# First attention: values projected straight into token rows, with the turned inputs as weights

**Profile.** One profiled execution on the slowest core, in us unless ns is written; L12 is line 12 of the kernel. 1 busy time (PEld: TensorE's weight loads), 2 busy tenths in 40 slices (PEclk: granted clock), 3 DMA queues, 4 the chain that ended last, 5 costly groups with the idle time before them and its releaser, 6 DMA issues.

```text
span 217.9 us, 4694 instructions; the slowest of 8 cores (215.3 to 217.9 us)
## 1 busy us (share of the span) xinstructions
PE 200.5 (92%) x1776; PEld 128.0 (59%) x1776; DVE 136.3 (63%) x297; ACT 124.1 (57%) x218; POOL 100.8 (46%) x149
## 2 busy tenths in 40 slices
PE   6889999999989889989889999999999999999994
PEld 6655554243443344538866757567767676576883
DVE  3698999648987766305648646474655748345851
ACT  2238969576776748872666655353535555445080
POOL 7262853999940002911620092744536281911270
PEclk9999999579999999999999999999999999999999
DMA  6999500000010000000000002443526161600001
GB/s 130 288 241 291 207 8 0 5 0 0 0 39 0 3 0 3 0 5 5 0 0 0 3 0 19 32 31 20 34 17 42 12 42 10 45 1 3 2 2 48
DMA packets 8933, 8.64 MB, mean 40 GB/s; under 512 B 1104, under 2 KB 7248, under 8 KB 8784
## 3 DMA queue, kind: packets, MB, share of 16 engines
q1 hardware_dynamic: 8912, 8.35, 22.6%
HBM read 6.31 MB, written 0.26 MB: 30 GB/s over the span
## 4 chain that ended last, share of the span: by engine, by line
PE 41%; issue 19%; POOL 18%; DVE 9%; ACT 7%; DMA 3%; SPq 1%; ACTq 0%; POOLq 0%; DVEq 0%
POOL a_probs L609 7%; POOL a_probs L601 6%; PE bank L734 5%; PE bank L790 5%; PE bank L780 4%; POOL a_probs L593 4%; DMA x_all<-in_x_all 3%; PE bank L869 2%; ACT a_probs L1214 2%; PE bank L982 2%; PE bank L724 2%; PE bank L676 2%; DVE a_neg_max L1434 2%; PE bank L1019 1%; PE bank L892 1%
## 5 line engine op out<-in xcount | busy, mean ns | idle before, releaser
L1434 DVE TENSOR_REDUCE a_neg_max<-bank 128x1 f32<-128x512 f32 x64 | 40.8, 685 | 10.7 <-PE bank L734 10.7
L1214 ACT ACTIVATE a_probs<-bank 128x1024 f32<-128x1024 f32 x32 | 32.5, 1026 | 15.3 <-PE bank L780 15.0
L1279 ACT ACTIVATE a_probs<-bank 128x1024 f32<-128x1024 f32 (+1 forms) x24 | 22.0, 952 | 20.7 <-PE bank L982 20.0
L593 POOL TENSOR_SCALAR_AFFINE_SELECT a_probs<-a_probs 128x256 f32<-128x256 f32 (+1 forms) x24 | 11.2, 484 | 45.6 <-ACT a_probs L1279 45.6
L564 POOL TENSOR_TENSOR f_rstd<-f_var,minus_half 128x2 f32<-128x2 f32 x8 | 5.5, 703 | 39.3 <-DVE f_var L1478 39.3
L1552 DVE TENSOR_REDUCE a_neg_max<-bank 128x2 f32<-128x768 f32 (+1 forms) x16 | 17.5, 1092 | 8.4 <-PE bank L950 8.4
L993 PE MATMUL bank<-a_probs,x_all 128*64 128x512 f32 (+3 forms) x128 | 20.8, 445 | 0.0
L790 PE MATMUL bank<-a_probs,a_v_stack 128*32 128x512 f32 x128 | 18.7, 632 | 0.8 <-ACT a_probs L1214 0.8
L1264 ACT ACTIVATE b_q<-bank,later_consts 128x512 fp32r<-128x512 f32 x10 | 6.9, 688 | 14.4 <-PE bank L916 14.2
L609 POOL TENSOR_TENSOR a_probs<-a_probs 128x512 f32<-128x512 f32 (+1 forms) x14 | 14.1, 1008 | 1.1
L982 PE MATMUL bank<-b_k,b_k 64*128 64x256 f32 (+2 forms) x88 | 14.0, 321 | 0.0
(11 more groups left out here) (203 smaller groups left out, 492.4 us busy)
## 6 DMA issues: line engine op xcount, KB each, us to landing
x_all<-in_x_all SPq DMA_DIRECT2D x3, 512.0 KB, 8.5
a_probs<-b_recip_den SPq DMA_DIRECT2D x48, 32.0 KB, 3.4
b_raw<-in_wqk_b SPq DMA_DIRECT2D x1, 1024.0 KB, 16.4
wide_consts<-in_wide SPq DMA_DIRECT2D x1, 704.0 KB, 11.6
x_all<-in_x_all SPq DMA_DIRECT2D x2, 256.0 KB, 2.7
fc_q<-in_fc_q SPq DMA_DIRECT2D x2, 256.0 KB, 12.0
b_raw<-in_wv_b SPq DMA_DIRECT2D x1, 512.0 KB, 11.9
b_wo<-in_wo SPq DMA_DIRECT2D x1, 512.0 KB, 12.5
```

Source lines behind the costliest of these rows:

```text
L593: last = nc.gpsimd.affine_select(out=to, in_=to, compare_op=ALU.is_ge, fill=0.0, base=0, pattern=[[0, 4 // len(blocks)], [1, P]], channel_ ...
L1214: nc.scalar.activation(PR[kt][:, a:a + HALF + 1:HALF, :], score_slot(n), ACT.Exp, scale=SCALE_A).then_inc(exp_done, 1)
L1279: nc.scalar.activation(to, src, ACT.Exp, scale=SCALE_B).then_inc(b_exp, 1)
L1434: nc.vector.tensor_reduce(NMW[g % 2][:, qt, 32 * p:32 * p + 1], pM[n % 3][:], AX.X, ALU.max, negate=True)\
```

**Starting point.**

| what | value |
|---|---|
| time, median of 3 runs | 219.1 us (218.56 to 219.35) |
| profiled execution, its own time | 219.61 us |
| its span, slowest core (core 6) | 217.9 us |
| spans of the eight cores | 215.3 to 217.9 us |
| mean granted clock, cores 0, 1, 4 | 1.000 |
| mean granted clock, cores 2, 3, 5, 7 | 0.990 to 0.992 |
| mean granted clock, core 6 | 0.984 |
| PE busy, share of the span | 200.5 us, 92% |
| DVE busy | 136.3 us, 63% |
| ACT busy | 124.1 us, 57% |
| POOL busy | 100.8 us, 46% |
| L1418, copies into the value stack | 8, median 219 ns |
| L1186 in the chain of waits of the first 60 us | twice, 0.58 us each |

**Computes.**

```python
x = L0_attn_a_x                                   # (8, 512, 128)
x = x + attn_a(layernorm(x))                      # the change is in here
x = x + ffn(layernorm(x))
x = x + attn_b(layernorm(x))
x = x + ffn(layernorm(x))

def attn_a(x):                                    # 16 heads of 8
    qkv = x @ qkv_w.T + qkv_b                     # q, k, v: (b, h, n, 8)
    q, k = rotary(q), rotary(k)
    attn = softmax(einsum('abhqd,abhkd->abhqk', q, k) * 8 ** -0.5)
    out = einsum('abhqk,bhkd->abhqd', attn, v)
    return out @ proj_w.T + proj_b
```

**Change tried.** The turned inputs XT become the weights (128 features by 128 tokens) and `wv`, now 16 columns without padding, is what moves. For each unit eight matmuls give the values with tokens on the partitions, for four tiles of tokens and two batches. DVE adds the bias, held once for each partition in 32 columns, as it writes VS. The tensor VT, its copy on ACT, the four transposes, their two semaphores and the step `turn_v` are gone. The steps of `project_v` and `values` stay where they were. The first load of constants is 15 columns wider.

```diff
-FIRST = {"wqk": 64, "wv": 32, "bqk": 1, "bv": 1, ...
+FIRST = {"wqk": 64, "wv": HL * DA, "bqk": 1, "bv": GP * DA, ...
...
-            "turn_v": {0: -14, 1: -5, 2: -1, 3: 16},
...
-                for bl in range(BPG):
-                    last = nc.tensor.matmul(pV[u][32 * bl:32 * bl + 32, :], first("wv"), XT[SET[u]][:, bl, :],
-                                            start=True, stop=True)
+                for t in range(TT):
+                    for bl in range(BPG):
+                        at = (t * BPG + bl) * HL * DA
+                        last = nc.tensor.matmul(pV[u][:, at:at + HL * DA], XT[SET[u]][:, bl, t * P:(t + 1) * P], first("wv"),
+                                                start=True, stop=True)
                 last.then_inc(v_done, 1)
-
-            def turn_v(u):
-                pe.wait_ge(vt_copied, u + 1)
-                w = BPG * 32
-                for t in range(TT):
-                    last = nc.tensor.transpose(pV[u][:, t * w:(t + 1) * w], VT[:, t * P:(t + 1) * P], IDENT[0:w, 0:w])
-                last.then_inc(v_turned, 1)
...
-                if (u := unit_at(k, "turn_v")) is not None:
-                    turn_v(u)
...
-            def copy_vt(u):
-                act.wait_ge(v_done, u + 1)
-                wait(act, v_turned, u)
-                nc.scalar.activation(VT[:], pV[u][0:BPG * 32, :], ACT.Identity, bias=first("bv")[0:BPG * 32])\
-                    .then_inc(vt_copied, 1)
...
-                if (u := unit_at(k, "project_v")) is not None:
-                    copy_vt(u)
...
             def values_a(u):
-                dve.wait_ge(v_turned, u + 1)
+                dve.wait_ge(v_done, u + 1)
                 dve.wait_ge(v_set, 2 * NG)
-                src = pV[u][:, 0:TT * BPG * 32].rearrange("p (t b c) -> p t b c", t=TT, b=BPG)[:, :, :, 0:HL * DA]
-                for bl in range(BPG):
-                    last = nc.vector.tensor_copy(VS[u][:, :, bl * HL:(bl + 1) * HL, 0:DA],
-                                                 src[:, :, bl].rearrange("p t (h d) -> p t h d", h=HL))
-                last.then_inc(v_ready, 1)
+                src = pV[u][:, 0:TT * GP * DA].rearrange("p (t h d) -> p t h d", t=TT, h=GP)
+                bias = first("bv").rearrange("p (h d) -> p h d", h=GP).unsqueeze(1).broadcast_to([P, TT, GP, DA])
+                nc.vector.tensor_tensor(VS[u][:, :, :, 0:DA], src, bias, ALU.add).then_inc(v_ready, 1)
...
-        wv = np.concatenate([w[2, own].reshape(HL * DA, D).T, np.zeros((D, 32 - HL * DA), np.float32)], 1)
-        bv = np.zeros((P // 32, 32), np.float32)
-        bv[:, 0:HL * DA] = b[2, own].reshape(-1)
+        wv = w[2, own].reshape(HL * DA, D).T
+        bv = np.broadcast_to(b[2, own].reshape(-1), (P, BPG, HL * DA))
```

More of the change, by code:

```diff
@@ L48 @@
 R = range(2)
-FIRST = {"wqk": 64, "wv": 32, "bqk": 1, "bv": 1, "mask_q": 1, "mask_k": 1, "ones_k": 1, "half": HALF, "sel_out": 36,
+FIRST = {"wqk": 64, "wv": HL * DA, "bqk": 1, "bv": GP * DA, "mask_q": 1, "mask_k": 1, "ones_k": 1, "half": HALF, "sel_out": 36,
          "ident": P, "sel_q": P, "sel_k": P, "rot": N}
@@ L184, in program @@
         PARTS0 = sb("a_rotated_parts", [P, 2, N], F32R)
-        VT = sb("a_v_turned", [BPG * 32, N], F32)
         VS = [sb(f"a_v_stack{g}", [P, TT, GP, 32], F32) for g in range(NG)]
@@ L282, in program @@
         v_ready = sem("a_v_ready")
-        vt_copied = sem("a_vt_copied")
-        v_turned = sem("a_v_turned")
         hi_done = sem("a_hi_done")
@@ L1781, in lay_out @@
         bqk = np.stack([np.broadcast_to(x.reshape(-1), (BPG, 2 * HL * DA)) for x in (b_own, b_own[:, :, turned])])
-        wv = np.concatenate([w[2, own].reshape(HL * DA, D).T, np.zeros((D, 32 - HL * DA), np.float32)], 1)
-        bv = np.zeros((P // 32, 32), np.float32)
-        bv[:, 0:HL * DA] = b[2, own].reshape(-1)
-        parts = tables | {"wqk": wqk, "wv": wv, "bqk": bqk.reshape(P, 1), "bv": bv.reshape(P, 1)}
+        wv = w[2, own].reshape(HL * DA, D).T
+        bv = np.broadcast_to(b[2, own].reshape(-1), (P, BPG, HL * DA))
+        parts = tables | {"wqk": wqk, "wv": wv, "bqk": bqk.reshape(P, 1), "bv": bv.reshape(P, GP * DA)}
         rows = {"bp": i["L0_attn_a_proj_b"], "b2": i["L0_ffn_fc2_bias"],
```

**Effect.** Run time went up by 5.5%.

The changed kernel took 231.41 us (median of 7 runs, 229.69 to 233.88), beside 219.35 us for the kernel before in the same 7 rounds. The ratio is 1.0549 with a 95% interval of 1.0505 to 1.0593: 5.5% slower, about 12 us. The profiled execution took 231.35 us, the span of its slowest core (core 6) 229.5 us, and the spans of all eight are 222.8 to 229.5 us. Medians are over all runs; ratios, and readings of single cores over several executions, leave out runs in a second, slower state, so a ratio can differ a little from that of the medians beside it.

The account below looks back on a forecast made before the run. PE and DVE were taken to bound the kernel together. About 1 us of waits saved, nearly nothing on PE or DVE, some taken by DVE's reductions, gave 0.9 us less: 218.2 us, 8 times in 10 between 216.3 and 220.3.

Parts of the forecast that it names:

- The bound: From 24 to 34 us PE (9.63 of 10 us busy) and DVE (9.15) bound together; ACT has room at 7.74.
- The removals: Four ACT copies and 16 transposes gone: about 1 us of waits saved, and 0.3 us of PE transposes a unit.
- The price of the loads: Projection of each unit, 16 instructions with 128 x 128 weight loads: estimated 1.3 us, upper bound 2.3 us, against 1.05 before.
- The prediction's own way to the other side: Loads keep 0.14 us each, projections cost 2.2 us, time about 221.5 us; slower by over 0.5% had chance 0.20.
- The clock: PE's clock, 0.79 from 34 to 50 us before: a longer low stretch was named as a risk, without a size.
- then does as much as before: PE's account per unit: 0.25 us more in the projection, 0.3 us less in transposes, so nearly nothing changes.
- a longer stretch at the lower clock: On PE, named as acting the same way as dearer loads, towards a slower kernel; no size given.
- that side of the change: DVE trades two copies for one sum of twice the size, claimed to make no difference that counts.

Follow-up runs that it names:

- One narrow stretch: Kernel before plus eight 128 x 128-weight matmuls, 16 moving columns, into a scratch bank ahead of the first unit's old projection: 223.59 us, ratio 1.0112.
- a wide one: Kernel before plus the same eight matmuls into a scratch bank ahead of the first unit's projection, with 128 moving columns: 222.19 us, ratio 1.0063.

**Why the prediction was wrong.**

**The cause.** 218.2 us was forecast, in a range of 216.3 to 220.3, and 231.41 us was measured. The changed kernel is 5.5% slower because its projections of the values fill PE with weight loads and move almost nothing, after which the granted clock of TensorE falls to half (0.50, 1.2 GHz) on all eight cores and, on the slowest, stays there from 23.5 us to about 57 us. With 128 columns moving behind the same loads in place of 16, the clock stayed at 1.00 from 20 to 70 us on every core and the kernel was 0.6% slower than before (1.0031 to 1.0089) in place of 5.5%. So about 4.9% (1.0549 less 1.006), 10.7 us of 219.35, hangs on the number of moving columns. In all 24 readings of the changed kernel a core's mean clock was 0.962 or less, and in all 80 with 128 columns 0.984 or more.

**The bound: right.** It was said that PE and DVE bound the stretch from 24 to 34 us, with ACT at ease. PE's busy time of 9.63 of 10 us before meant that whatever slowed PE would show in full. It did: DVE fell from 9.15 to 5.33 us busy in that stretch as it waited, and in the chain of waits from 19 to 60 us PE has all but about 3%.

**The removals: about right.** About 1 us of waits was to be saved, 0.9 us in the net sum. With the copy and the transposes taken out alone (the values then stay unturned) the kernel took 220.56 us beside 221.12, a ratio of 0.9959 (0.9915 to 1.0003): 0.9 us, by itself not quite clear of zero. On cores that held the full clock for a whole execution the mean span went from 216.3 to 215.2 us, which bears it out. What of this is waits and what transposes was not taken apart; of the 2.3 us of idle time behind the copy, 0.7 were PE's own and 1.6 its weight loader's.

**The price of the loads: mis-sized.** The projection of one unit was put at 1.3 us, 0.25 us over the old 1.05. It measured 1.96 us, or 0.91 us more, 3.6 us over four units. The estimate leaned on the transposes (four in 0.40 us), whose moving side is 64 columns and which run as one instruction each; the better row was the output product, eight instructions with 128 x 128 loads in 1.16 us. The loads set the pace there, one in 0.11 us, and narrowing what moves does not lower it: 16 columns took 1.96 us and 128 columns 2.05. The prediction's own way to the other side, with 2.2 us a projection, was nearer. The Trainium skill, in "TensorE: Matmul & The Clock Gate", section "LDWEIGHTS (loading the stationary operand)", gives a load as its columns divided by 1.2 in nanoseconds, which is an estimate of 107 ns for 128 columns. The trace agrees at the full clock, with one load every 111 ns (16 loads in 1.86 us, less the 0.19 us of the last, over 15); at half the clock it was one every 210 ns.

This term accounts for the 0.6% that is left with the clock kept up: 1.3 us slower, where the removals give back 0.9. On cores that held the full clock the mean span was 217.8 us with 128 columns moving, 216.3 in the kernel before and 215.2 with the removals alone, so the four longer projections (2.05 us each) cost 2.5 us. PE's extra 4.0 us (2.05 less 1.05, four times) did not come through whole: part of it took the place of the transposes and of the 2.5 us in which PE had stood idle between 17 and 60 us (43 less 40.52 busy). That split is worked out from the rows, not tried.

**The clock: the step that failed.** The prediction put PE's account at "then does as much as before" and gave the clock no term in its sum: it named a longer stretch at the lower clock only in half a sentence, as something that "would act the same way", with no time. The runs put 10.7 of the 12 us there. The windows of the kernel before held a warning: its slowest core had a mean clock of 0.79 from 34 to 50 us while PE was busy for 14.97 of 16 us, so the clock had fallen without PE ever standing idle for long. The question to ask was what PE did in its busy time. The old projection moved 4 x 512 columns in 1.05 us; the new one moves 16 x 16 in 1.96. In the changed kernel five of eight cores fell after the first of these stretches and three after the second; with the third the clock fell again on the seven cores where it had come back, and behind the fourth on none.

The Trainium skill, in "TensorE: Matmul & The Clock Gate", section "What's actually happening", says that a monitor in the hardware sets the clock by how busy PE has been. If the profile's busy share is taken for that, the trace disagrees: the share was 10.00 us of 10 from 24 to 34 us, at a clock of 0.50. What differed between the kernel whose clock fell and the one whose clock stayed at 1.00 was whether 16 or 128 columns moved behind the same loads.

**Late units alone.** With the changed projection in units 2 and 3 only, the clock was full from 20 to 36 us and then fell on seven of eight cores, for about 10 us each; the kernel took 225.15 us beside 221.12 (1.0082 to 1.0228). The eighth core ran the same instructions at a mean clock of 0.997 and ended after 215.2 us, the others after 220.2 to 224.7. Its 215.2 us are as early as the full-clock cores of the kernel before (215.3 to 215.8 us), so what the late projections cost the others is the clock.

**What stays open.** One narrow stretch added to the kernel before brought the clock down on three cores of eight, for 3.4 to 6.8 us, and its time (1.0112, 1.002 to 1.0205) is not clear of that of a wide one (1.0063, 1.0027 to 1.0099). Why the same stretch tips one core and not its neighbour, and how much of the long low spell is due to each of the first three projections, was not taken apart. A changed projection in the first two units alone was not tried.

**What to carry to other kernels.**

When operands are swapped so that the large one becomes the weights, count the loads: with 128 x 128 weights and few moving columns each instruction costs its load, here 0.11 us at the full clock, with 16 columns behind it as with 128. And where PE is the bound, price the clock as well as the time: a stretch of loads reads as fully busy, yet can be followed by microseconds at half the clock, so look at the granted clock of every core around it. If such a stretch can't be avoided, columns that nobody needs may be nearly free: eight times as many here cost 0.09 us a projection and took 4.6% off the changed kernel's time (from 1.0549 of the time before to 1.006).

**What the runs showed of the hardware.**

- The granted clock fell to 0.50 while the profile showed PE busy without a gap; 16 moving columns behind each load were followed by it on all eight cores, 128 columns on none, from 20 to 70 us.
- One such stretch does not always do it: the same 1.96 us tipped three cores of eight and left five at 1.00 from 20 to 30 us.
- Weight loads slow down nearly as much as the clock does: back to back, 128 x 128 loads started every 0.11 us at 1.00 and every 0.21 us at 0.50, and the projection as a whole went from 1.96 to 3.59 us.
- DVE's single sum over 128 x 128 elements with the bias took 282 ns at the median, in place of two copies of 219 ns, so that side of the change was sound.
